# Cross-attention plus expert attention on one core: split projections, one-contraction cross values, a search on minima, and one list for the opening

**Trace summary.** How to read it: one execution, slowest core, us unless ns; L and a number is a source line. 1 busy time by engine, 2 the same in 40 slices (tenths; PEclk the granted TensorE clock), 3 DMA queues, 4 the chain that set the end, 5 groups by cost and what they waited for, 6 DMA issues and landing times.

```text
span 441.4 us, 9405 instructions
## 1 busy us (share of the span) xinstructions
PE 394.4 (89%) x3624; PEld 275.1 (62%) x3624; DVE 347.2 (79%) x663; ACT 216.7 (49%) x550; POOL 318.0 (72%) x377
## 2 busy tenths in 40 slices
PE   0763689999999999999999898899999999999964
PEld 0562358778788787687887656656565554554543
DVE  2533969889888998898989889899998874883734
ACT  1277344647648466566483354554644444343331
POOL 4034357878879688788887997769989994794711
PEclk9955879999999999999999999999999999999969
DMA  8900000000000000000002014600000000000000
GB/s 289 398 3 1 1 1 1 1 1 1 2 2 1 1 1 2 3 1 1 1 1 97 1 48 145 189 4 3 0 1 0 1 3 0 1 12 2 13 0 24
DMA packets 5308, 13.94 MB, mean 32 GB/s; under 512 B 784, under 2 KB 1936, under 8 KB 5264
## 3 DMA queue, kind: packets, MB, share of 16 engines
q1 hardware_dynamic: 5264, 13.35, 8.8%
HBM read 12.83 MB, written 0.52 MB: 30 GB/s over the span
## 4 chain that ended last, share of the span: by engine, by line
PE 75%; DVE 10%; POOL 6%; ACT 5%; issue 2%; DMA 1%; POOLq 0%; DVEq 0%; SPq 0%; ACTq 0%
PE ps L795 23%; PE ps L588 6%; PE ps L590 5%; PE ps L589 5%; PE ps L563 5%; PE ps L787 4%; PE ps L663 3%; PE ps L498 3%; PE ps L620 3%; PE ps L532 3%; PE ps L596 3%; PE ps L868 2%; POOL gy L1644 2%; PE ps L520 2%; PE ps L873 2%
## 5 line engine op out<-in xcount | busy, mean ns | idle before, releaser
L1307 DVE TENSOR_TENSOR gy<-ps,gate 128x512 f32<-128x512 f32 x128 | 84.9, 684 | 11.0 <-PE ps L590 8.3
L1644 POOL TENSOR_TENSOR gy<-gy 128x512 f32<-128x512 f32 x62 | 81.8, 1319 | 13.2 <-DVE gy L1307 13.1
L1710 POOL TENSOR_TENSOR g_lo<-gy,g_hi 128x512 fp32r<-128x512 f32 x54 | 71.0, 1338 | 12.9 <-ACT g_hi L1138 12.6
L1578 DVE TENSOR_TENSOR gy<-ps,oT_all 128x512 f32<-128x512 f32 x84 | 54.6, 681 | 15.5 <-PE ps L787 15.3
L588 PE MATMUL ps<-wv_hi,srcT_hi 128*128 128x512 f32 x128 | 59.2, 462 | 4.4 <-DVE gy L1307 3.4
L1138 ACT ACTIVATE g_hi<-gy 128x512 fp32r<-128x512 f32 x54 | 33.8, 630 | 37.1 <-DVE gy L1578 25.8
L589 PE MATMUL ps<-wv_lo,srcT_hi 128*128 128x512 f32 x128 | 51.0, 399 | 0.0
L590 PE MATMUL ps<-wv_hi,srcT_lo 128*128 128x512 f32 x128 | 51.0, 398 | 0.0
L1646 POOL TENSOR_TENSOR gy<-gy 128x256 f32<-128x256 f32 x62 | 47.1, 759 | 4.9
L795 PE MATMUL ps<-g_lo,wo_hi 64*128 64x512 f32 x160 | 50.4, 626 | 0.0
L1710 POOL TENSOR_TENSOR g_lo<-x_att,g_hi 128x512 fp32r<-128x512 f32 x26 | 34.6, 1334 | 10.2 <-ACT g_hi L1138 10.0
(11 more groups left out here) (204 smaller groups left out, 853.7 us busy)
## 6 DMA issues: line engine op xcount, KB each, us to landing
oT_all<-in_Wv SPq DMA_DIRECT2D x8, 512.0 KB, 11.4
big_w<-in_Wo SPq DMA_DIRECT2D x8, 512.0 KB, 3.6
x_all<-in_x SPq DMA_DIRECT2D x1, 512.0 KB, 3.5
c_all<-in_ctx SPq DMA_DIRECT2D x1, 512.0 KB, 4.3
gy<-in_mask SPq DMA_DIRECT2D x1, 512.0 KB, 6.1
Wq_sb<-in_Wq SPq DMA_DIRECT2D x1, 512.0 KB, 7.1
Wk_sb<-in_Wk SPq DMA_DIRECT2D x1, 512.0 KB, 7.9
late_w<-in_const_sel SPq DMA_DIRECT2D x1, 512.0 KB, 3.5
```

Of the source, the lines that this page charges most:

```text
L1307: dve.tensor_tensor(gy[:, h % 4], Y[h % 2].rearrange("p (e n) -> p e n", e=E), gate[:, i % 2, 0, h, :].unsqueeze(2).broadcast_to([P, E, HD ...
L1578: dve.tensor_tensor(g_ring[(STEPS * hf + s) % RING], BC[s % 4], oT_all[:, 2 * quad + pair, hf * HTOK:(hf + 1) * HTOK], ALU.mult).then_inc( ...
L1644: pool.tensor_tensor(g[:, :, 0:4, :], g[:, :, 0:4, :], g[:, :, 4:8, :], ALU.add).then_inc(f_es.sem, 1)
L1710: pool.tensor_tensor(g_lo[:, q % 4, :], g_ring[(STEPS * hf + s) % RING], g_hi[:, q % 4, :].bitcast(F32), ALU.subtract).then_inc(p_lo.sem, 1)
```

**Starting point.**

| what | value |
|---|---|
| median of three runs | 443.41 us |
| the profiled execution: time, span of the trace | 443.18 us, 441.4 us |
| TensorE (PE) busy, instructions | 394.4 us, 89%, 3624 |
| VectorE (DVE) | 347.2 us, 79%, 663 |
| ScalarE (ACT) | 216.7 us, 49%, 550 |
| GpSimd (POOL) | 318.0 us, 72%, 377 |
| chain that ended last, by engine | PE 75%, DVE 10%, POOL 6%, ACT 5%, issue 2%, DMA 1% |

**Task.**

```python
# cross attention, x and ctx are [16, 64, 128]
xn, kvn = layer_norm(x), layer_norm(ctx)
q = xn @ w_q;  k, v = split(kvn @ w_kv)
attn = softmax(where(mask == 0, -1e9, q k^T * 8**-0.5))      # per sequence and head
x = x + (attn @ v) @ w_proj + b_proj
# expert attention on src = layer_norm(x)
q = rope(einsum('bsd,hdp->bhsp', src, Wq));  k = rope(einsum('bsd,hdp->bhsp', src, Wk))
s = sigmoid(einsum('bsd,hed->bhse', src, Wsel_v));  gv = s where s is among its best 2 of 8, else 0
v = einsum('bsd,bhse,hedp->bhsp', src, gv, Wv)
o = softmax(q k^T / 8) @ v
src2 = einsum('bhsp,bhse,hepd->bsd', o, go, Wo)               # go: as gv, from Wsel_o
x = x + ln(y + relu(y @ W1 + b1) @ W2 + b2),  y = ln(src + src2)
```

**Change tried.**

- The q and k projections take the split source (high, low) against split weights in three passes, instead of one float32 matmul. Wq and Wk are split in the opening: ScalarE rounds, GpSimd subtracts.
- The cross values of a head take both sequences in one contraction over 128 rows. `x_v` is block-shaped with zeros, its row sums in a column of their own. The output is by parity of the head, so the turn becomes four 64x64 matmuls and w_proj's rows are reordered.
- The top-2 search works on 1 + exp(-logit) by minima; only the two winners (64 numbers a row) are turned into sigmoids, not all 256. GpSimd builds the gates in three operations, not two.
- ScalarE writes the masked q blocks and the values of the cross attention from PSUM (six operations); VectorE keeps only the keys.
- The spare room for cross tile 1 is gone. Opening and tile 0 are written as one list for each engine. The lists of later tiles have another order.
- The expert selectors, W1 and W2 are loaded later.

```diff
@@ TensorE @@
             def f_project(i, half):
-                pe.wait_ge(g_srcT.sem, g_srcT.at(i))
+                pe.wait_ge(f_low.sem, f_low.at(i))
+                if first(i):
+                    pe.wait_ge(wqk_lo.sem, half + 1)
...
+                hi, lo = srcT_hi[:, i % 2], srcT_lo[:, i % 2]
                 for c in range(2):
-                    mm = pe.matmul(dst[:, 512 * c:512 * c + 512], srcT[:, i % 2],
-                                   w[:, 8 * c:8 * c + 8, :].rearrange("p h s -> p (h s)"), start=True, stop=True)
+                    part = slice(512 * c, 512 * c + 512)
+                    pe.matmul(dst[:, part], hi, w_hi[half][:, part], start=True, stop=False)
+                    pe.matmul(dst[:, part], hi, w_lo[half][:, part], start=False, stop=False)
+                    mm = pe.matmul(dst[:, part], lo, w_hi[half][:, part], start=False, stop=True)
             def x_values(j, half):
...
-                for k in range(XH // 2 * half, XH // 2 * (half + 1)):
-                    for b in range(2):
-                        h = (k + XH // 2 * b) % XH
-                        rows = slice(SEQ * b, SEQ * b + SEQ)
-                        mm = pe.matmul(x_o_bank(r, h)[rows, (XD + 1) * (h % 8):(XD + 1) * (h % 8 + 1)],
-                                       r.att[rows, h, :], r.v[rows, h, :], start=True, stop=True)
+                for h in range(XH // 2 * half, XH // 2 * (half + 1)):
+                    own, at = slice(SEQ * (h % 2), SEQ * (h % 2) + SEQ), 2 * (XD + 1) * (h // 2)
+                    mm = pe.matmul(X0[own, at:at + 2 * (XD + 1)], x_att[:, h, :],
+                                   x_v[:, h, :, :].rearrange("p b d -> p (b d)"), start=True, stop=True)
             def x_otrans(j):
-                pe.transpose(r.X1[:, 0:P], r.o[:, :, :].rearrange("p h d -> p (h d)"), ident).then_inc(xs_ot.sem, 1)
+                for a in range(2):
+                    own = slice(SEQ * a, SEQ * a + SEQ)
+                    for b in range(2):
+                        to = slice(SEQ * b, SEQ * b + SEQ)
+                        mm = pe.matmul(X1[own, to], x_o[own, to], ident[own, own], start=True, stop=True)
             def f_value(i, h):
...
-                    if first(i):
-                        pe.wait_ge(xs_x2.sem, xs_x2.at(1))
-                        pe.wait_ge(wv_split.sem, 3)
-                        pe.wait_ge(wv_split_dve.sem, 5)
+                if first(i) and h % 2 == 0:
+                    mine, done = (POOL_PIECES, wv_split) if h // 2 in POOL_PIECES else (DVE_PIECES, wv_split_dve)
+                    pe.wait_ge(done.sem, mine.index(h // 2) + 1)
             def tile(i, d, g, x):
...
+                f_value(i, 6)
+                f_value(i, 7)
                 if x is not None:
                     x_scores(x, 0)
+                f_qtrans(i)
+                f_ktrans(i)
+                if x is not None:
                     x_scores(x, 1)
-                f_qtrans(i)
-                f_value(i, 6)
-                f_value(i, 7)
-                f_ktrans(i)
                 f_value(i, 8)
@@ ScalarE @@
+            def x_cut(j):
+                act.wait_ge(xs_proj.sem, xs_proj.at(j))
+                q = X0[:, 2 * P:3 * P].rearrange("p (b s) -> p b s", b=2)
+                for k in range(4):
+                    act.activation(x_qd[:, :, k // 2, k % 2, :], q, ACT.Copy,
+                                   scale=head_block[:, k:k + 1]).then_inc(xs_cut.sem, 1)
+                for b in range(2):
+                    own = slice(SEQ * b, SEQ * b + SEQ)
+                    act.activation(x_v[own, :, b, 0:XD], X0[own, 0:P].rearrange("p (h d) -> p h d", d=XD),
+                                   ACT.Copy).then_inc(xs_cut.sem, 1)
@@ VectorE @@
             def x_blocks(j):
                 dve.wait_ge(xs_proj.sem, xs_proj.at(j))
-                q = r.X0[:, 2 * P:3 * P].rearrange("p (b o s) -> p b o s", b=2, o=1)
-                dve.tensor_tensor(r.qd[:].rearrange("p b a h s -> p b (a h) s"), q.broadcast_to([P, 2, 4, SEQ]),
...
-                dve.tensor_scalar(r.v[:, :, 0:XD], r.X0[:, 0:P].rearrange("p (h d) -> p h d", d=XD), 1.0, None,
-                                  ALU.mult).then_inc(xs_qk.sem, 1)
+                dve.wait_ge(xs_cut.sem, xs_cut.at(j))
+                dve.tensor_tensor(x_kT[:], X0[:, 3 * P:4 * P], keep_k[:, j, :], ALU.mult).then_inc(xs_qk.sem, 1)
             def g_top2(g, start, end):
-                if at(1):
-                    dve.reciprocal(sg[:], lg_e[:]).then_inc(g_sig.sem, 1)
-                    dve.tensor_reduce(top[:, 0, :], sg[:], AX_X, ALU.max).then_inc(g_top.sem, 1)
+                    dve.tensor_reduce(top[:, 0, :], one_e[:], AX_X, ALU.min).then_inc(g_top.sem, 1)
...
+                    if k > 0 and at(k + 6):
+                        dve.reciprocal(top[:], top[:]).then_inc(g_sig.sem, 1)
             def tile(i, d, g, x):
...
-                if x is not None:
-                    x_soft(x)
                 if g is not None:
                     g_top2(g, 3, 4)
-                f_gate_value(i, 6)
                 f_gate_value(i, 7)
                 if g is not None:
                     g_top2(g, 4, 5)
+                if x is not None:
+                    x_soft(x)
@@ GpSimd @@
             def g_gates(g):
...
-                pool.tensor_tensor(oh1[:], oh1[:], oh2[:], ALU.add).then_inc(g_gate.sem, 1)
-                pool.wait_ge(g_gate.sem, g_gate.at(g, 1))
+                pool.tensor_tensor(oh1[:], oh1[:], wide(top[:, 0, :]), ALU.mult).then_inc(g_gate.sem, 1)
+                pool.tensor_tensor(oh2[:], oh2[:], wide(top[:, 1, :]), ALU.mult).then_inc(g_gate.sem, 1)
+                pool.wait_ge(g_gate.sem, g_gate.at(g, 2))
@@ the opening: TensorE's list before (then tile(0, None, 1, 2)) and after @@
-            x_transpose(0)
-            x_transpose(1)
-            x_project(0)
-            x_project(1)
-            x_scores(0, 0)
-            x_scores(0, 1)
-            x_scores(1, 0)
-            x_ptrans(0)
...
+                x_otrans(0)
+                x_out(0)
+                x_transpose(1)
+                g_transpose(0)
+                g_logits(0)
+                f_project(0, 0)
+                x_project(1)
+                f_project(0, 1)
+                x_scores(1, 0)
+                x_scores(1, 1)
+                f_value(0, 0)
+                f_qtrans(0)
+                f_ktrans(0)
+                x_ptrans(1)
+                f_value(0, 1)
+                x_values(1, 0)
+                x_values(1, 1)
+                f_value(0, 2)
...
@@ the opening: GpSimd's list after @@
+                x_rstd(0, 0, HEAD_TILES)
+                x_rstd(1, HEAD_TILES, TILES)
+                wqk_low(0)
+                wv_low(0)
+                wqk_low(1)
+                wv_low(2)
+                f_rstd(0)
+                f_rot_k(0)
+                g_gates(0)
+                wv_low(4)
+                f_expert_sum(0, 0)
...
```

More of the change, by code:

```diff
@@ L171, in build @@
         wq_sb, wkv_sb, wproj_sb = xw[:, 0:DIM], xw[:, DIM:3 * DIM], xw[:, 3 * DIM:4 * DIM]
-        Wq_sb = sb("Wq_sb", [P, H, HD])
-        Wk_sb = sb("Wk_sb", [P, H, HD])
+        with ExitStack() as arrival_qk:
+            Wq_sb, Wk_sb = [arrival_qk.enter_context(nc.sbuf_tensor(n, [P, H, HD], F32)) for n in ("Wq_sb", "Wk_sb")]
+        wqk_lo_sb = sb("wqk_lo_sb", [P, 2, H * HD], F32R)
         wsel_sb = sb("wsel_sb", [P, 2 * H * E])
@@ L207, in build @@
         x_att = sb("x_att", [P, XH, SEQ])
+        with ExitStack() as early:
+            wqk_hi_sb = early.enter_context(nc.sbuf_tensor("wqk_hi_sb", [P, 2, H * HD], F32R))
         late_w = sb("late_w", [P, 16, P])
         x_rc = sb("x_rc", [P, XH])
-        x_o = sb("x_o", [P, XH, XD])
+        x_o = sb("x_o", [P, XH * XD])
         x_oT = sb("x_oT", [P, P])
@@ L227, in build @@
         oh2 = sb("oh2", [P, 2 * H, E])
-        l2 = lg_e
+        l2 = sg
+        one_e = lg_e
         kk = sb("kk", [P, 2 * H])
@@ L551, in g_logits @@
             def g_logits(g):
+                if first(g):
+                    pe.wait_ge(loads["wsel"].sem, 16)
                 pe.wait_ge(g_srcT.sem, g_srcT.at(g))
@@ L601, in f_qtrans @@
             def f_qtrans(i):
+                if first(i):
+                    pe.wait_ge(f_rot.sem, f_rot.at(i))
                 if not first(i):
@@ L634, in d_gtrans @@
             def d_gtrans(i):
+                if first(i):
+                    pe.wait_ge(loads["idb"].sem, 16)
                 pe.wait_ge(f_go.sem, f_go.at(i))
@@ L761, in _, with opening @@
-            pe.wait_ge(loads["qk"].sem, 32)
-            f_project(0, 0)
-            f_project(0, 1)
-            x_values(1, 0)
-            x_values(1, 1)
-            x_otrans(1)
-            x_out(1)
-            pe.wait_ge(loads["idb"].sem, 16)
-            tile(0, None, 1, 2)
+            def opening():
+                x_transpose(0)
+                x_project(0)
+                x_scores(0, 0)
+                x_scores(0, 1)
```

(205 more changed lines are left out.)

295 lines of the change are left out of this document (119 added, 176 removed).

**Predicted.** TensorE was taken to set the pace of the tiles between 86 and 234 us, with slack in the opening; 443.4 - 4.4 (projections) - 5 (cross values) + 0.8 (transposes) + 1 (waits) - 5 (opening) = 430.8, called 430.5 us, range 423 to 438 us.

**After the run.** Run time went down by 1.3%.

The changed kernel takes 438.50 us (median of four runs, 437.57 to 440.02), the kernel before 442.82 us in the same comparison (four runs, one more than in the table of before): a ratio of 0.9874, 95% interval 0.9842 to 0.9905. That is 4 to 7 us faster, where some 12 us were forecast; the time lies 0.5 us above the range.

A forecast was written before the change was run, and what follows sets the result against it.

The forecast's parts named there:

- The projections: q and k in the tiles: twelve passes (2.82 us) for four matmuls (3.45 us), 0.63 us less in each of seven tiles, 4.4 us.
- The cross values: Cross attention in the tiles: half as many records, still 31 ns each, 1.0 us less in each of five tiles, 5 us.
- The four small transposes: Turn of the cross values: four small transposes instead of one, some 0.15 us more a tile.
- The opening: Before tile 1: tile 0 released from cross tile 1, that tile's work beside it, 5 us less.
- The price of the splits: Opening: GpSimd splits wq, wk and four pieces of wv in front of tile 0's sums; no size given.
- The waits: New waits, 1 us in all: second half of cross scores comes later, close to the exponentials and turn needing it.

**Why the prediction was right and wrong.**

The measured gain of 1.3% is TensorE time taken off in the tiles that it fills. From the first value product of tile 1 to that of tile 6 the kernel before needs 149.0 us, the changed one 142.8 us, with TensorE busy 99.7% of it: 6.2 us, more than the whole 5.6 us between the spans of the two traces. The sum forecast 12.6 us. Of the 7 us that are missing, the opening accounts for 5.3 us (0.3 us more instead of 5 us less) and the last tile for 1.6 us (0.95 us more instead of 0.63 us less).

**The projections: right.** Three passes 0.23 us apart instead of a float32 matmul were forecast to save 0.63 us in each of seven tiles. With one float32 matmul again and all else of the change left in, a tile took 29.2 instead of 28.57 us and the kernel 3.8 us more (ratio 0.9959 against 0.9874). Tile 6 kept 0.47 us of it, and only the last tile got nothing.

**The cross values: size right, reason wrong.** The forecast was 1.0 us less, by half as many records of 31 ns each. They take 1.04 instead of 1.97 us, counted to the next start. But with two contractions a head again, 64 records in all, they took 1.04 us as well and the tile stayed at 28.57 us. Most of it is that the kernel before used only two diagonal quarters of the array (64 rows by 64 columns each) at a time: the same 64 records in such an order took 1.76 us, and a tile 0.66 us more. That is 0.72 of the 0.93 us; the rest is open. That the number came out is luck in part: fewer records were not the reason. The new layout, which puts a head's rows by its parity, uses all four. The four small transposes, allowed 0.15 us a tile, cost 0.3 us.

**The opening: the step that failed.** "With tile 0 released from cross tile 1 and that tile's work beside it, I estimate 5 us less": it was 0.3 us more. The first value product did start 8 us sooner (49.3 us), but the second only 1.2 us sooner (57.5 us), and the first gated value 0.2 us later (59.2 us). From there to tile 1 TensorE is busy 22.9 of 25.4 us, and 24.2 of 25.3 us in the kernel before, so what isn't won ahead of 59 us can hardly be won behind it. Ahead of it, cross tile 1 was not gone but moved in every engine's list: its exponentials run at 31 us in the kernel before and at 52 us in the changed one, and its result comes at 63.6 instead of 57.5 us, amid tile 0. TensorE's clock doesn't account for the missing gain: from 56 to 64 us it was granted 0.84 in the changed kernel and 0.69 in the kernel before. Releasing a tile from a wait isn't the same as releasing it from the work. The runs speak against single culprits:

- With tile 0's gates ready 8 us sooner, tile 1 started 0.6 us sooner and the ratio was 0.9876, against 0.9874. (The gated values themselves came only 3 us sooner, behind a splitting of Wv.)
- With two of GpSimd's four Wv pieces given to VectorE, it was 0.9871.
- With the projections undone and no splitting of Wq and Wk at all, tile 1 started at 84.09 us, against 84.31 us in the kernel before. So even without the new work of the splits the one list gained 0.2 us, not 5. (Under a rebuilding of the old lists without the splits tile 1 started at 86.96 us; 2.4 us of that seem to be the rebuilding's.)

What the one list does is to hide the splits: with them, tile 1 starts 3.0 us later under the old lists (90.0 against 87.0 us) and 0.5 us later under the new one. These are single executions, and TensorE's clock alone moved such a start by some 2 us in others. That cross tile 1's moved chain is what holds the rest is read from the chain of waits; no run took that chain out, so it is argued and not shown.

**The price of the splits** was named in the prediction but stood in no term of its sum. By the medians, undoing only the passes costs 3.8 us and undoing passes and splits together 2 us, which would put the splits at 1.7 us; the start of tile 1 puts them at 0.5 us. The intervals allow both, so the splits take back some of what the passes give, and how much stays open.

**The waits: 1 us allowed, in the wrong place.** Tiles 1 to 5 show none: TensorE idles 0.4 us in all of them, where it idled 1.2 us before. Each got 1.25 us shorter, where the terms of the sum give 0.63 + 1.0 - 0.15 = 1.48 us ahead of waits; the transposes make up most of the difference. Tile 7 is 0.95 us longer, where 0.63 us less was forecast. The changed kernel's timeline there, TensorE's and then VectorE's:

```profile
266.97 1.20 PE L588 MATMUL ps<-params,qk 128*128 128x128 f32 x9 [1.18 <-DVE f_rc L1396]
```

```profile
264.80 1.95 DVE L1372 TENSOR_REDUCE v<-gy 128x128 f32<-128x1024 f32 x1
...
266.67 0.25 DVE L1396 RECIPROCAL f_rc<-ps 128x16 f32<-128x16 f32 x1
```

The turn of q and k waits for this reciprocal (TensorE is idle 1.18 us ahead of it). In the new tile list it stands behind gated value 5, which in the last tile is followed by the 1.95 us sum on VectorE; in the old list it stood ahead of both. Tile 7 took 26.27 to 26.31 us in all nine other kernels too, whatever their projections, values and opening, so TensorE's savings never counted there. That the reciprocal's new place is the reason is read from this trace; no run moved it back alone.

The total fell outside the range since its most uncertain term, the 5 us of the opening, was the one that no row bore out: the rows showed idle time in the opening, not what would fill it.

**What to carry to other kernels.**

In a stretch where one engine is busy without a gap, a change's worth can be summed from the distances between starts, to a tenth of a microsecond. In a stretch where none is full, idle time is no estimate of a gain: follow the chain that ends last past the wait that is taken away, and count the work that is moved into its place. Small matmuls of 64 rows and 64 columns (here with nine moving columns) should be ordered so that they go round all four quarters of the array, before anything is rebuilt to join them. Alternating between two diagonal quarters isn't enough: it took 1.76 us where four quarters took 1.04 us.

**What the runs showed of the hardware.**

Two subtractions of 128x1024 float32 on VectorE and GpSimd at the same time, GpSimd's started first: VectorE's takes 3.36 to 3.38 us instead of 1.22 us, GpSimd's stays near 2.35 us in the same pairs. In the changed kernel VectorE's started first (28.44 us, for 1.51 us), and it was GpSimd's, from 28.82 us on, that took 3.36 us. The Trainium skill, Trainium Architecture — The Big Picture, section "What this means for kernel authors", calls the port pair that the two engines share an exclusive lock and not a split of bandwidth; the numbers agree, since 3.4 us is close to the sum of both (1.22 and 2.35 us), and the one that started second paid.

In the changed kernel the granted clock is given as 1.00 for 40 to 44 us, and yet two passes of the projections there, from the chain of waits, lie as far apart as at half speed:

```profile
41.00 0.43 PE ps L557
41.43 0.43 PE ps L558
```

From 45.0 us on the distance is 0.23 us. So the early part of the clock column, ahead of its first drop, can't be relied on here; the distance between starts can. The Trainium skill, TensorE: Matmul & The Clock Gate, section "Wait — 56ns, not 53.3ns?", gives 426.7 ns for 512 columns at 1.2 GHz, which these rows match, and 215.7 ns at 2.4 GHz, where this case's passes stay at 0.23 us.
